# Attention with routed values on one core: token products four steps behind the turned tiles, ranks before mixed values

## The chip, the cores and the metric

The kernel runs on one core of a Trainium2 chip. The metric is the device time of one execution in microseconds (us), the median of several runs. The engines have the names of the profile: PE (TensorE, matmul) with PEld (its weight loads), DVE (VectorE), ACT (ScalarE), POOL (GpSimd) and SP (SyncE, which here only issues DMAs). Each engine runs its own list of instructions in order, and engines wait for one another on semaphores.

## The reference

The input x has 2 sequences of 2048 tokens with 256 features, in float32. Two blocks follow each other, each added to its input:

```python
x = x + rnn(layernorm(x))        # h = tanh(x Wi' + bi + h Wh' + bh), token after token
x = x + attention(layernorm(x))
# attention, with h = 8 heads of 64 and e = 5 experts:
q, k = x @ Wq, x @ Wk
gl_v = (x @ Ws).reshape(b, t, 8, 5)
wv = topk_mask(gl_v, 2) * sigmoid(gl_v)
xv = einsum('btd,edk->btek', x, Wv)
v = einsum('bthe,btek->bhtk', wv, xv)
attn = softmax(q * 64**-0.5 @ k.T) @ v
mask_o = topk_mask((x @ Wd).reshape(b, t, 8, 5), 2)
out = einsum('bthe,bthk,ekd->btd', mask_o, attn, Wo)
```

## The kernel before

**The recurrence** comes first. Each sequence is cut into 64 pieces of 32 tokens that run side by side (128 partitions), so it takes 32 steps and a warm-up. The states stand with features on the partitions. `back_to_rows(s)` (L1014) turns the states of step s to rows of tokens in a bank of `mx_ps`, VectorE adds x (`add_row`, L729) and measures the row for the second norm (`measure`, L735). 20 of the 32 rows are turned beside the recurrence (`AT_ONCE`), 12 after it.

**The stretch between recurrence and attention** is what the change is about. It has 16 steps j, one for each pair of rows s = 2j, 2j + 1 (that is one tile of 128 tokens of each sequence). The parts are:

- ScalarE normalises the rows (`normalise(s)`, L1297), GpSimd having worked out scale and offset (`normalisers`, L588) in four parts of 8 rows.
- TensorE turns pair j to features on partitions (`transpose_pair`, L975, into `av` or `sum_ps` by turns), and ScalarE copies it to `x2_t` (L1317).
- `token_products(t)` (L1084), t = 0 to 31, two for each j, multiplies a tile with the weights of the expert values and of both sets of gate logits (400 columns). The product stands in bank `s_ps[t % 2]`. ScalarE's `tokens(t)` (L1301) takes it out in three copies: an exponential of the value logits to `gates`, the logits, and the expert values to `tok_sb`, which SyncE stores to memory (L443).
- `project(key)` (L858) makes 512 keys or queries of the first pair of heads. Seven of them belong to this stretch (`FIRST`). ScalarE keeps each in two forms.
- `maximum(m)`, m = 0 to 17 here, is a product of queries with keys on TensorE (L872) into `mx_ps`, of which VectorE takes the row maxima (L641). TensorE's maximum m waits until VectorE has done m - 1 (`mx_free`). The maxima of one unit give the shift of its exponentials.
- The top two of five experts are found by ranks, in seven groups of tiles (`ROUTED`). VectorE's `compare(n)` (L784) makes four comparisons of logits, after the copies of the group's tokens (`tok_out`) and after GpSimd has counted the ranks of the group before (`ranked`). GpSimd's `count_ranks(n)` (L498) subtracts and adds them in eight instructions. `sigmoids(n)` (L795) and `choose(n)` (L800) on VectorE end in `gates`.
- GpSimd's `values(t, part)` (L517) mixes the expert values of two tiles with the gates, in four parts: two multiplications, a wide addition, two narrow ones. Eight t belong to the first pair of heads. It reads `xv_c`, loaded again by SyncE (`load_values`, L378).

In these 16 steps the token products of tile pair j - 1 stand in step j, directly behind the turning of pair j. The first maximum stands in step 5, and from there one a step (`MAXIMA_BESIDE`); two in step 14, two in step 15 with a third between the last products, and four behind everything. VectorE's order has the compares between the maxima at fixed numbers m. GpSimd's order is written in L616: after rank group 0 the values t = 0 and 1, then rank group 1, rank group 2, values 2, rank group 3, values 3, rank group 4, values 4, rank group 5, values 5, rank group 6.

**The attention** runs 32 units (4 pairs of heads by 2 sequences by 4 blocks of 512 queries), each of 16 steps g (128 keys), two steps a block. For each g: ScalarE puts the shift into a pair of banks (`seed`), TensorE adds scores, ScalarE takes the exponential to `probs` (6 buffers, `PBUF`), TensorE multiplies with the values (`product`, L908, which for tile j waits for `v_ready`), VectorE and GpSimd add up the low and the high half for the denominators (`add_low`, `add_high`, L572). An exponential waits until the additions of the step six back are done. In the first unit GpSimd's list also has values 6 and 7 in steps 8 to 15 (L626), in later units the values of the next pair in steps 0 to 7, and `mix` of the outputs in steps 9 to 14. The first unit begins with `spread_shift(0)`, which waits for the last maximum, the last projection and the last token copies.

SyncE's list (L433 to L452) has two stores of x1 and the weights of the next pair, then 16 steps: stores of token values, between them the third and fourth store of x1 (steps 1 and 3), a wait until all rows are turned back (step 5), and the loads of `xv_c`.

Of the kernel before, what the change touches and what calls it, by code (L numbers as in the profile page):

```python
# [61 lines left out]
MAXIMA_BESIDE = [(0,), (1,), (2,), (3,), (4,), (5,), (6,), (7,), (8,), (9, 10), (11, 12, 13)]  # L62
# [89 lines left out]
def layer(nc, x, wi_t, wh_t, bi, bh, wq, wk, w_tok, wo, out):  # L152
# [5 lines left out]
    with ExitStack() as ctx:  # L158
# [207 lines left out]
        with nc.Block() as block:  # L366

            @block.sync
            def _(sp):
# [65 lines left out]
                load_weights(1)  # L435
                for j in range(JT):
                    if j in (1, 3):
                        store_rows1(2 + j // 2)
                    if j == 5:
                        sp.wait_ge(back, L)  # L440
                    for t in (B * j, B * j + 1):
                        sp.wait_ge(tok_out, 3 * t + 3)
                        sp.dma_start(xv_dram[t % B, t // B], tok_sb[:, t % TOKBUF, :]).then_inc(xv_stored[t % TOKBUF], 16)  # L443
                    for t in {5: (0, 1), 6: (2,), 9: (3,), 10: (4,), 14: (5,)}.get(j, ()):
                        load_values(t)
                    if j == 14:
                        sp.dma_start(wo_sb[:, 0:2, :], wo[0:2 * P].rearrange("(c p) d -> p c d", p=P)).then_inc(wo_in, 16)
                        sp.dma_start(wo_sb[DH:P, 2, :], wo[2 * P:XV]).then_inc(wo_in, 16)
# [33 lines left out]
            def _(pool):  # L482
# [133 lines left out]
                for n, ts in enumerate(((0, 1), (), (2,), (3,), (4,), (5,), ())):  # L616
                    count_ranks(n)
                    for t in ts:
                        for part in range(4):
                            values(t, part)  # L620
                for g in range(STEPS + BLOCK):
# [4 lines left out]
                    if u == 0:  # L626
                        if j >= 8:
                            values(4 + j // 4, j % 4)
                    elif u <= NU - NCH and j < 8:
                        values(((u - 1) // NCH + 1) * (JT // 2) + 2 * ((u - 1) % NCH) + j // 4, j % 4)  # L630
# [7 lines left out]
            def _(eng):  # L638
# [173 lines left out]
                compare(0)  # L812
                for m in range(UNIT + EARLY):
                    if m in (2, 4, 6, 8):
                        compare(m // 2)
                    elif m == 11:
                        compare(5)
                    maximum(m)
                    if m in (0, 2, 4, 6, 8):
                        sigmoids(m // 2)  # L820
                    elif m == 11:
                        sigmoids(5)
                    if m in (2, 4, 6, 8):
                        choose(m // 2 - 1)
                    elif m == 11:
                        choose(4)
# [24 lines left out]
            def _(pe):  # L851
# [241 lines left out]
                for j in range(JT):  # L1093
                    rows = list(range(AT_ONCE + 4 * j, min(AT_ONCE + 4 * j + 4, L)))
                    pe.wait_ge(norm2, 2 * j + 2)
                    if j >= 2:
                        pe.wait_ge(tp2_out, DC * (j - 1))
                    transpose_pair(j, j, x_sb, tk, tp2)
                    for s in rows[0:2]:
                        back_to_rows(s)  # L1100
                    if j and j % 4 == 0:
                        project(("k", 0, j // 4 - 1))
                        project(("q", 0, j // 4 - 1))
                    if j == 0:
                        for s in rows[2:4]:
                            back_to_rows(s)
                    else:
                        token_products(B * (j - 1))
                        for s in rows[2:4]:
                            back_to_rows(s)  # L1110
                        if j == JT - 1:
                            project(FIRST[-1])
                        for m in MAXIMA_BESIDE[j - 5][0:1] if 5 <= j else ():
                            maximum(m)
                        token_products(B * (j - 1) + 1)
                        for m in MAXIMA_BESIDE[j - 5][1:2] if 5 <= j else ():
                            maximum(m)
                token_products(B * (JT - 1))
                maximum(MAXIMA_BESIDE[-1][2])
                token_products(B * (JT - 1) + 1)  # L1120
                for m in range(14, UNIT + EARLY):
                    maximum(m)
# [50 lines left out]
            def _(act):  # L1173
# [140 lines left out]
                for j in range(JT):  # L1314
                    act.wait_ge(tp2, j + 1)
                    for k in range(DC):
                        a(x2_t[:, k, :, j * P:(j + 1) * P].rearrange("p b (s c) -> p b s c", s=2),  # L1317
                          tk[j % 2][:, 2 * k * P:2 * (k + 1) * P].rearrange("p (s b c) -> p b s c", s=2, b=B),
                          ACT.Copy).then_inc(tp2_out, 1)
                    if j and j % 4 == 0:  # L1320
                        keep(("k", 0, j // 4 - 1))
                        keep(("q", 0, j // 4 - 1))
                    for b in range(B if j else 0):
                        tokens(B * (j - 1) + b)
                        if b == 0 and j == JT - 1:
                            a(ident_r[:], ident[:], ACT.Copy).then_inc(ident_copied, 1)
                            keep(FIRST[-1])
                    for s in range(2 * j + 4, min(2 * j + 6, L)):
                        normalise(s)
                for b in range(B):  # L1330
                    tokens(B * (JT - 1) + b)
# [62 lines left out]
```

## Time and profile before

| | us |
|---|---|
| median of 3 runs | 1588.06 (1586.19 to 1588.36) |
| the profiled execution | 1589.12 |
| its span, first to last instruction | 1587.2 |
| PE busy | 1511.8 |
| POOL busy | 1314.5 |
| ACT busy | 1237.8 |
| DVE busy | 1070.7 |
| first pair turned after the recurrence (PE) | at 119.50 |
| first `spread_shift` (PE) | at 220.40 |

Times in the timeline are counted from the first instruction. The mean granted clock of TensorE over the span is 0.988 of full speed. Busy times are averages over stages that have different limits; the recurrence, the stretch up to 220 us and the attention are to be read apart.

### The profile page before, as it was taken

Reading aid. Unit: us, or ns where it says so; the run is one execution under the profiler, and the core shown is the slowest. Engines: PE = TensorE matmul, PEld = TensorE weight load, DVE = VectorE, ACT = ScalarE, POOL = GpSimd, SP = SyncE. Lnnn points to the kernel's source line nnn. Section 1 sums busy time; section 2 is a strip of 40 time slices with the busy share of each in tenths; the row PEclk is TensorE's granted clock in tenths of the full one; section 3 lists DMA queues with packets and bytes.
Section 4 is the critical chain, followed back from the end, with each engine's and each line's share of the span. In section 5 each row is a group of like instructions: output and inputs, shape, how many; then the busy total and the mean of one; then the engine's idle time right before and its main releaser. Section 6 shows DMA issues by size and latency. Waiting matters only on the chain.

```text
span 1587.2 us, 23365 instructions
## 1 busy us (share of the span) xinstructions
PE 1511.8 (95%) x7505; PEld 628.9 (40%) x7505; DVE 1070.7 (67%) x1417; ACT 1237.8 (78%) x1583; POOL 1314.5 (83%) x1201
## 2 busy tenths in 40 slices
PE   6979779999999999999999999999999999999997
PEld 6965333333333333333333333333333333333433
DVE  7155568777777777777777766666676677777532
ACT  3436538888888888888888888888888888888883
POOL 1025867889999999999999998888988989998766
PEclk9999979999999999999999999999999999999999
DMA  3007221011011101001111122111121101100112
GB/s 137 1 6 192 70 63 30 11 30 31 22 46 31 31 23 34 24 28 31 37 47 48 47 69 53 52 52 54 48 53 49 29 21 30 31 14 15 34 41 60
DMA packets 79689, 68.41 MB, mean 43 GB/s; under 512 B 34833, under 2 KB 74833, under 8 KB 79057
## 3 DMA queue, kind: packets, MB, share of 16 engines
q1 hardware_dynamic: 79568, 66.94, 14.9%
q8 instruction: 60, 0.98, 0.3%
q14 instruction: 61, 0.49, 0.2%
HBM read 50.55 MB, written 16.37 MB: 42 GB/s over the span
## 4 chain that ended last, share of the span: by engine, by line
PE 69%; ACT 10%; issue 4%; DVE 2%; POOL 1%; ACTq 0%; DVEq 0%
PE av L917 27%; PE s_ps L905 19%; ACT probs L1190 9%; PE mx_ps L884 8%; PE s_ps L868 7%; PE s_ps L971 2%; PE s_ps L925 2%; PE s_ps L931 2%; PE s_ps L957 1%; PE mx_ps L971 1%; DVE tops L644 1%; DVE sum_ps L672 1%; POOL sum_hi L585 1%; ACT s_ps L1218 0%; POOL mixed_o L559 0%
## 5 line engine op out<-in xcount | busy, mean ns | idle before, releaser
L644 DVE TENSOR_REDUCE tops<-mx_ps 128x2 f32<-128x1024 f32 x512 | 625.1, 1221 | 324.6 <-PE mx_ps L884 322.0
L585 POOL TENSOR_TENSOR sum_hi<-sum_hi,probs 128x512 f32<-128x512 f32 x448 | 572.8, 1278 | 104.4 <-ACT probs L1190 91.6
L1190 ACT ACTIVATE probs<-s_ps 128x1024 f32<-128x1024 f32 x512 | 497.4, 1022 | 162.6 <-PE s_ps L905 104.6
L1218 ACT ACTIVATE s_ps<-shift_t 128x1024 f32<-128x1024 f32 x510 | 515.2, 1024 | 44.9 <-DVE y L693 21.0
L905 PE MATMUL s_ps<-q_s,k_s 64*128 64x512 f32 x2048 | 491.2, 598 | 2.7 <-ACT s_ps L1218 2.3
L917 PE MATMUL av<-probs,v_sb 128*64 128x512 f32 x2048 | 490.9, 600 | 0.0
L884 PE MATMUL mx_ps<-k_hi,q_hi 64*128 64x512 f32 x1024 | 294.8, 572 | 19.8 <-DVE tops L644 18.6
L672 DVE TENSOR_TENSOR sum_ps<-probs,sum_ps 128x512 f32<-128x512 f32 x416 | 287.3, 691 | 35.5 <-ACT probs L1190 16.1
L905 PEld LDWEIGHTS s_ps<-q_s,k_s 64*128 64x128 f32 x2048 | 179.8, 185 | 158.8 <-ACT s_ps L1218 112.7
L917 PEld LDWEIGHTS av<-probs,v_sb 128*64 128x64 f32 x2048 | 132.7, 136 | 250.1 <-issue 232.7
L884 PEld LDWEIGHTS mx_ps<-k_hi,q_hi 64*128 64x128 f32 x1024 | 96.1, 184 | 339.9 <-DVE tops L644 230.1
L559 POOL TENSOR_TENSOR mixed_o<-o_rows,chosen 128x640 f32<-128x640 f32 x128 | 158.6, 1261 | 10.4 <-issue 4.9
L529 POOL TENSOR_TENSOR mixed_v<-xv_c,gates 128x640 f32<-128x640 f32 x128 | 158.7, 1261 | 6.4 <-DVE gates L805 5.2
L298 POOL TENSOR_TENSOR sm<-st 128x8 f32<-128x8 f32 x4 | 0.8, 210 | 106.6 <-DVE st L737 106.6
L536 POOL TENSOR_TENSOR mixed_v<-mixed_v 128x512 f32<-128x512 f32 x64 | 82.4, 1288 | 0.5
L570 POOL TENSOR_TENSOR acc<-acc,mixed_o 128x640 f32<-128x640 f32 x48 | 74.5, 1551 | 0.2
L565 POOL TENSOR_TENSOR acc<-acc,mixed_o 128x640 f32<-128x640 f32 x48 | 74.2, 1546 | 0.2
L868 PE MATMUL s_ps<-xn_t,w_odd 128*64 128x512 f32 x256 | 62.4, 608 | 3.0 <-ACT probs L1190 0.4
L868 PE MATMUL s_ps<-xn_t,w_even 128*64 128x512 f32 x256 | 61.3, 604 | 2.5 <-ACT probs L1190 0.4
L1264 ACT ACTIVATE h_t<-s_ps,bias 128x128 f32 (+1 forms) x86 | 26.8, 363 | 38.0 <-PE s_ps L1009 38.0
L542 POOL TENSOR_TENSOR v_sb<-mixed_v 128x256 f32<-128x256 f32 x64 | 48.8, 762 | 4.2
L585 POOL TENSOR_TENSOR sum_hi<-probs 128x512 f32<-128x512 f32 x32 | 45.7, 1429 | 7.8 <-ACT probs L1190 7.8
(133 smaller groups left out, 1165.4 us busy)
## 6 DMA issues: line engine op xcount, KB each, us to landing
xv_c<-xv_dram SPq DMA_DIRECT2D x64, 320.0 KB, 3.1
shift_t<-shift_dram SPq DMA_DIRECT2D x29, 512.0 KB, 5.5
xv_dram<-tok_sb SPq DMA_DIRECT2D x32, 160.0 KB, 1.8
x_sb<-x SPq DMA_DIRECT2D x4, 1024.0 KB, 8.0
x_dram<-xn SPq DMA_DIRECT2D x8, 512.0 KB, 6.5
x<-x_dram SPq DMA_DIRECT2D x32, 128.0 KB, 2.4
out<-y SPq DMA_DIRECT2D x64, 64.0 KB, 2.3
acc_dram<-acc SPq DMA_DIRECT2D x4, 640.0 KB, 3.5
```

Of the source, the lines that this page charges most:

```text
L529: linked(e.tensor_tensor(mixed_v[:, j], xv_c[t % 3][:, j].unsqueeze(1).to_broadcast([P, 2, E, DH]), gates[:, p // PAIRS, 2 * n + j, p % PA ...
L536: linked(e.tensor_tensor(m[:, :, 0:4:2, :], m[:, :, 0:4:2, :], m[:, :, 1:4:2, :], ALU.add), v_link, v_links)
L559: linked(e.tensor_tensor(mixed_o[:, j], o_rows[:, 2 * batch + j].unsqueeze(2).to_broadcast([P, 2, E, DH]), chosen[:, 2 * batch + j].unsque ...
L585: e.tensor_tensor(a, a0, x, ALU.add).then_inc(hi_added, 1)
L644: v.tensor_reduce(tops[:, u % 2, i, c, :], mx_ps[:], AX.X, ALU.max).then_inc(mx_free, 1)
L672: v.tensor_tensor(to[:], x, former, ALU.add).then_inc(lo_added, 1)
L868: ins = mm(bank_of(key)[half, :], w_pair[p % 2][:, k, 0 if what == "k" else 1, half], tokens[:, k, :], start=(k == 0), stop=(k == DC - 1))
L884: ins = mm(mx_ps[:, h, :], q_hi[u % SLOTS][HALVES[h], i * P:(i + 1) * P], k_hi[p % 2][HALVES[h], c * CH:(c + 1) * CH], start=True, stop=True)
L905: mm(s_ps[2 * pair_of(g) + h], k_s[p % 2][HALVES[h], j * P:(j + 1) * P], q_s[u % SLOTS][HALVES[h], :], start=False, stop=True, skip_group_ ...
L917: ins = mm(av[HALVES[h], :], v_sb[p % 2][:, j, h, :], probs[g % PBUF][:, h, :], start=(j == 0), stop=(j == UNIT - 1))
L1190: a(probs[g % PBUF][:], s_pair[pair_of(g)][:], ACT.Exp, scale=SCALE).then_inc(exp_done, 2)
L1218: a(s_pair[pair_of(g)][:], shift_t[u % 2][:].bitcast(F32), ACT.Copy).then_inc(seed_in, 1)
```

## The change

TensorE and ScalarE now run 20 steps instead of 16 (`JT + LAG`, `LAG = 4`). In step j, pair j is turned (j < 16) and all four of its rows are turned back at once. The projections stay at j = 4, 8 and 12, and the last key projection is at j = 16, ahead of token products. The token products and copies of tile pair j - 4 come in step j (from j = 4), each followed by at most one maximum. The maxima stand at steps given by `MAXIMA_BESIDE`, from step 5 to 19. VectorE compares, takes sigmoids and chooses behind the maxima 3, 5, 7, 9, 11 and 15, compare first. GpSimd counts rank group 1 before any values and mixes only values 0 to 3 in this stretch, one after each of rank groups 1 to 4; values 4 to 7 come in the first unit, spread over steps 0 to 13. SyncE issues all stores of x1 and waits for the turned rows before the first store of token values.

```diff
-MAXIMA_BESIDE = [(0,), (1,), (2,), (3,), (4,), (5,), (6,), (7,), (8,), (9, 10), (11, 12, 13)]
+LAG = 4
+MAXIMA_BESIDE = {5: (0, 1), 6: (2,), 7: (3,), 9: (4, 5), 10: (6,), 11: (7,), 13: (8, 9), 14: (10,), 15: (11,),
+                 16: (12, 13), 17: (14, 15), 18: (16,), 19: (17,)}
+COMPARED_AFTER = {3: 0, 5: 1, 7: 2, 9: 3, 11: 4, 15: 5}
...
+                store_rows1(2)
+                store_rows1(3)
+                sp.wait_ge(back, L)
                 for j in range(JT):
-                    if j in (1, 3):
-                        store_rows1(2 + j // 2)
-                    if j == 5:
-                        sp.wait_ge(back, L)
...
-                for n, ts in enumerate(((0, 1), (), (2,), (3,), (4,), (5,), ())):
+                for n, ts in enumerate(((), (0,), (1,), (2,), (3,), (), ())):
                     count_ranks(n)
...
                     if u == 0:
-                        if j >= 8:
-                            values(4 + j // 4, j % 4)
+                        for n in range(8 * j // 7, 8 * (j + 1) // 7) if j < 14 else ():
+                            values(4 + n // 4, n % 4)
...
-                compare(0)
                 for m in range(UNIT + EARLY):
-                    if m in (2, 4, 6, 8):
-                        compare(m // 2)
-                    elif m == 11:
-                        compare(5)
                     maximum(m)
-                    if m in (0, 2, 4, 6, 8):
-                        sigmoids(m // 2)
-                    elif m == 11:
-                        sigmoids(5)
-                    if m in (2, 4, 6, 8):
-                        choose(m // 2 - 1)
-                    elif m == 11:
-                        choose(4)
+                    if m in COMPARED_AFTER:
+                        n = COMPARED_AFTER[m]
+                        compare(n)
+                        sigmoids(n)
+                        if n:
+                            choose(n - 1)
...
-                for j in range(JT):
-                    rows = list(range(AT_ONCE + 4 * j, min(AT_ONCE + 4 * j + 4, L)))
...
+                for j in range(JT + LAG):
+                    if j < JT:
+                        rows = list(range(AT_ONCE + 4 * j, min(AT_ONCE + 4 * j + 4, L)))
+                        pe.wait_ge(norm2, 2 * j + 2)
+                        if j >= 2:
+                            pe.wait_ge(tp2_out, DC * (j - 1))
+                        transpose_pair(j, j, x_sb, tk, tp2)
+                        for s in rows:
+                            back_to_rows(s)
+                    if j and j % 4 == 0 and j < JT:
                         project(("k", 0, j // 4 - 1))
                         project(("q", 0, j // 4 - 1))
...
+                    elif j == JT:
+                        project(FIRST[-1])
+                    for b in range(B if j >= LAG else 0):
+                        token_products(B * (j - LAG) + b)
+                        for m in MAXIMA_BESIDE.get(j, ())[b:b + 1]:
                             maximum(m)
```

ScalarE's loop (L1314) has the same shape: the copy of pair j, the kept projections, the copies of the token products of pair j - 4, then the normalising of rows 2j + 4 and 2j + 5.

## Rows read from the trace of the kernel before

**Rows 1.** The page, its first part: busy time, share of the span, instructions.

```profile
PE 1511.8 (95%) x7505; PEld 628.9 (40%) x7505; DVE 1070.7 (67%) x1417; ACT 1237.8 (78%) x1583; POOL 1314.5 (83%) x1201
```

**Rows 2.** Table of waits, 119 to 240 us: engine, line, for whom, sum, times, longest.

```profile
PE mx_ps L884 <- DVE tops L644: 15.4, 9, 8.0
```

**Rows 3.** Timeline of PE: start, length of the group (us), tile and count, idle before.

```profile
119.50 1.08 PE L978 MATMUL av<-ident,x_sb 128*128 128x128 f32 x4 [4.36 <-issue]
...
154.66 3.65 PE L868 MATMUL s_ps<-xn_t,w_even 128*64 128x512 f32 x16
...
161.66 0.60 PE L978 MATMUL sum_ps<-ident,x_sb 128*128 128x128 f32 x4
162.09 1.51 PE L1089 MATMUL s_ps<-w_tok_sb,xn_t 128*128 128x400 f32 x4
163.53 0.50 PE L884 MATMUL mx_ps<-k_hi,q_hi 64*128 64x512 f32 x2
163.96 1.61 PE L1089 MATMUL s_ps<-w_tok_sb,xn_t 128*128 128x400 f32 x4
...
175.35 0.80 PE L884 MATMUL mx_ps<-k_hi,q_hi 64*128 64x512 f32 x2 [7.99 <-DVE tops L644]
...
220.40 1.94 PE L893 MATMUL s_ps<-ident_r,shift 128*128 128x128 f32 x8 [1.64 <-DVE shift L651]
...
265.22 1.11 PE L893 MATMUL s_ps<-ident_r,shift 128*128 128x128 f32 x8
```

**Rows 4.** Timeline of DVE.

```profile
122.46 0.41 DVE L731 TENSOR_TENSOR xn<-mx_ps,x_sb 128x256 f32<-128x256 f32 x1
...
123.12 0.41 DVE L731 TENSOR_TENSOR xn<-mx_ps,x_sb 128x256 f32<-128x256 f32 x1
...
142.72 1.16 DVE L792 TENSOR_TENSOR above<-logit 128x512 f32<-128x512 f32 x2 [10.55 <-ACT tok_sb L1310]
...
150.97 1.22 DVE L644 TENSOR_REDUCE tops<-mx_ps 128x2 f32<-128x1024 f32 x1
...
172.57 0.69 DVE L792 TENSOR_TENSOR above<-logit 128x256 f32<-128x256 f32 x2 [11.02 <-POOLq L509]
...
174.09 1.21 DVE L644 TENSOR_REDUCE tops<-mx_ps 128x2 f32<-128x1024 f32 x1
...
200.53 2.06 DVE L792 TENSOR_TENSOR above<-logit 128x256 f32<-128x256 f32 x2
...
205.14 0.45 DVE L797 TENSOR_SCALAR gates<-gates 128x160 f32<-128x160 f32 x1
...
207.72 1.21 DVE L644 TENSOR_REDUCE tops<-mx_ps 128x2 f32<-128x1024 f32 x1
```

**Rows 5.** Timeline of POOL: one `values`, one rank group, the first rank group.

```profile
143.50 5.06 POOL L505 TENSOR_TENSOR rank<-rank,above 128x512 f32<-128x512 f32 x4 [4.48 <-DVE above L792]
...
178.30 2.47 POOL L529 TENSOR_TENSOR mixed_v<-xv_c,gates 128x640 f32<-128x640 f32 x2 [0.27 <-POOL rank L505]
...
183.90 2.83 POOL L505 TENSOR_TENSOR rank<-rank,above 128x256 f32<-128x256 f32 x4
...
188.97 2.47 POOL L529 TENSOR_TENSOR mixed_v<-xv_c,gates 128x640 f32<-128x640 f32 x2 [0.27 <-POOL rank L505]
```

**Rows 6.** Windows: busy us (instructions) of each engine, then PEclk, DMA share, GB/s.

```profile
175.00:180.00 5.00, 4.65 (x12) 2.64 (x13) 3.97 (x7) 0.85 (x4) 4.34 (x8) 0.55 0.00 0
...
218.00:220.00 2.00, 0.76 (x2) 0.25 (x2) 1.20 (x1) 0.00 (x0) 0.00 (x0) 0.50 0.14 51
...
590.00:630.00 40.00, 39.56 (x188) 14.12 (x186) 29.03 (x34) 34.90 (x39) 39.58 (x34) 1.00 0.14 37
```

**Rows 7.** The page, DMA issues: count, KB each, median us to landing.

```profile
xv_dram<-tok_sb SPq DMA_DIRECT2D x32, 160.0 KB, 1.8
...
x_dram<-xn SPq DMA_DIRECT2D x8, 512.0 KB, 6.5
```

**Rows 8.** ACT's exponentials 1, 12, 13; the page's group of POOL's additions.

```profile
229.56 1.02 ACT L1190 ACTIVATE probs<-s_ps 128x1024 f32<-128x1024 f32 x1 [2.26 <-PE s_ps L905]
...
259.79 1.94 ACT L1190 ACTIVATE probs<-s_ps 128x1024 f32<-128x1024 f32 x2 [0.40 <-issue]
...
L585 POOL TENSOR_TENSOR sum_hi<-sum_hi,probs 128x512 f32<-128x512 f32 x448 | 572.8, 1278 | 104.4 <-ACT probs L1190 91.6
```

More of the change, by code:

```diff
@@ L1091, in token_products @@
                     last.then_inc(tok, 1)
-                for j in range(JT):
-                    rows = list(range(AT_ONCE + 4 * j, min(AT_ONCE + 4 * j + 4, L)))
[L1095 to L1101, printed above, removed]
+                for j in range(JT + LAG):
[8 more added lines that the diff above has]
+                    if j and j % 4 == 0 and j < JT:
                         project(("k", 0, j // 4 - 1))
                         project(("q", 0, j // 4 - 1))
[L1104 to L1113, printed above, removed]
-                            maximum(m)
[L1115 to L1122, printed above, removed]
+                    elif j == JT:
[3 more added lines that the diff above has]
+                        for m in MAXIMA_BESIDE.get(j, ())[b:b + 1]:
+                            maximum(m)
                 pe.wait_ge(ident_copied, 1)
@@ L1313, in _ @@
                     normalise(s)
[L1314 to L1320, printed above, removed]
+                for j in range(JT + LAG):
+                    if j < JT:
+                        act.wait_ge(tp2, j + 1)
+                        for k in range(DC):
+                            a(x2_t[:, k, :, j * P:(j + 1) * P].rearrange("p b (s c) -> p b s c", s=2),
+                              tk[j % 2][:, 2 * k * P:2 * (k + 1) * P].rearrange("p (s b c) -> p b s c", s=2, b=B),
+                              ACT.Copy).then_inc(tp2_out, 1)
+                    if j and j % 4 == 0 and j < JT:
                         keep(("k", 0, j // 4 - 1))
                         keep(("q", 0, j // 4 - 1))
[L1323 to L1327, printed above, removed]
+                    elif j == JT:
+                        keep(FIRST[-1])
+                        a(ident_r[:], ident[:], ACT.Copy).then_inc(ident_copied, 1)
+                    for b in range(B if j >= LAG else 0):
+                        tokens(B * (j - LAG) + b)
                     for s in range(2 * j + 4, min(2 * j + 6, L)):
                         normalise(s)
-                for b in range(B):
-                    tokens(B * (JT - 1) + b)
                 act.wait_ge(stored, 16 * 4 * B)
```

## The prediction

> **What bounds the kernel now.** I read the page first, for the engines' shares: TensorE is busy for 95% of the span [rows 1], and in the long loop over the units no other view shows it waiting for much. So a change outside that loop pays only where TensorE stands still outside it. The table of waits for the stretch before the loop comes next: TensorE waited 15.4 us for VectorE's reductions, of which one wait is 8.0 us [rows 2]. TensorE's timeline then gives the place: the first maximum after 167 us starts at 175.35 with that wait ahead of it [rows 3]. VectorE's timeline gives the cause: its `compare` at 172.57 had stood 11.02 us for GpSimd, which had to finish `ranked` for the former group [rows 4]. GpSimd's timeline shows what it did meanwhile: mixing values, 5.60 us for one `values(t)` (178.30 to 183.90), and only then counting ranks, 4.8 us a group [rows 5]. In the old order two `values` (11.2 us) stand between rank groups 0 and 1, and that is the 11.02. The last view is the granted clock: 0.55 of full speed in the 5 us around the stall's end and 0.50 at 218 to 220 us, where only maxima with pauses are left, so TensorE enters the attention loop at its lower level, 1.2 GHz [rows 6].
>
> The stretch to compare runs from the first turned pair at 119.50 to the first `spread_shift` at 220.40: 100.9 us [rows 3].
>
> **TensorE's work in it does not change.** From steady iterations [rows 3]: a turned pair 0.43 us (161.66 to 162.09), one tile's token products 1.44 (162.09 to 163.53), one maximum 0.43 (163.53 to 163.96), a key and a query projection together 3.6 (3.65 for 16 products, each next one queued behind). In all 16 x 0.43 + 32 x 1.44 + 18 x 0.43 + 7 x 1.8 + 24 single transposes at the pair's rate (2.6) = 76 us. So at most some 25 us are to be had in this stretch, and what follows asks how many of them the new order takes. I follow the new loop, step j by step j; all times in us.
>
> **The first four steps (j = 0 to 3)** hold no token products any more, only pairs and the twelve rows turned back. VectorE needs 0.66 a row (122.46 to 123.12) [rows 4] and each row's bank waits for it: twelve rows from 121.1 last until about 129.3, with the waits for pairs between. Before, token products filled these gaps. Pair 4 ends at 129.5, the two projections at 133.1, token products 0 and 1 at 136.0. TensorE loses about 3 us here against full work. The rows turned back end earlier, so the second half of the norms no longer holds anybody: ScalarE normalises tile rows 16 and on from step 6 (about 144), and GpSimd has their normalisers long before.
>
> **SyncE's queue.** The two stores of x1 and the wait for all 32 rows now stand ahead of the first store of token values. By 131 the queue is through; token tile 0 is ready at about 135, so nobody queues behind that wait. Each token store lands in 1.8 and a store of x1 in 6.5 at the median [rows 7]; ScalarE wants the first buffer again at tile 4, at about 142. Priced at nothing; if the x1 stores still filled the DMA engines, 1 or 2 us.
>
> **Steps 5 to 11.** Step 5 takes 0.43 + 2 x 1.44 + 2 x 0.43 = 4.2 (ends 140.2), steps 6 and 7 take 3.74 each (147.8), step 8 with projections 6.9 (154.6). The first compare starts when token tile 7 is copied, at 148.5. It, one reduction and the reciprocals took 8.25 in the old run (142.72 to 150.97) [rows 4], so 7.1 without the reduction: done at 155.6, before maximum 4 at 156.9. Rank group 0 takes GpSimd about 8.6 (5.06 for its first four subtractions and additions, scaled by 4.8/2.83 from the smaller group) [rows 5]: done near 157.5. Compare 1 then comes after maximum 5, at 160, and finds ranks ready. From here the cycle is: compare 1.5 if GpSimd only counts ranks (172.57 to 174.09), 3.5 if GpSimd is mixing (200.53 to 205.14 less one reduction of 1.14), then sigmoids and choice 2.6 (205.14 to 207.72) [rows 4]. GpSimd: ranks 4.8, then one `values` 5.6, 10.4 in a cycle.
>
> Ranks 1 end at 165.7, `values(0)` at 171.3, ranks 2 at 176.1, `values(1)` 181.7, ranks 3 186.8, `values(2)` 192.4, ranks 4 197.2, `values(3)` 202.8, ranks 5 208.1. Compares start at 160.1, 167.3, 178.9, 188.2 and 200.4 (groups 1 to 5): none waits for a rank group of 11 us any more; the slack to `ranked` is 1.4 to 3.2.
>
> **What is late next** is VectorE itself: while it works through compare, sigmoids and choice (3.5 + 2.6 = 6.1), the next reduction stands behind them, and TensorE may issue one maximum but not the one after. That costs 0.6 at maximum 7 (ready 165.1), 2.3 at maximum 11 (186.0), 2.4 at maximum 13 (195.0) and 2.8 at maximum 17 (206.8): 8 us instead of the 15.4 of [rows 2]. Step by step TensorE is at 166.5 (j = 11), 173.4, 177.6, 181.4, 187.4, 195.4, 199.2, 202.5, and with the last tile's products at 208.7 (j = 19). Its three copies end at 209.5 (0.8, an estimate for 0.45 and two short ones), and the spread waits for them. The old tail, where the last four maxima ran alone and VectorE paced them, is gone. **The first spread is then issued at 209.6 instead of 220.40: 10.8 us gained.**
>
> A rule bears on the 3.5. The rows say that two-input compares beside GpSimd's multiplications take 3.5 instead of 1.5 [rows 4]. The Trainium skill ("SBUF — State Buffer", "SBUF: two separate sides") says that VectorE with two SBUF inputs and GpSimd take one shared pair of ports by an exclusive lock for a whole instruction, and the loser blocks. The trace agrees in direction, with these 2 us.
>
> **The clock.** The first scores ran at 0.50: `spread_shift` 1.94 for 8 products against 1.11 at 265.22 [rows 3]. Spread, scores, second spread, its copy and scores 1 follow one another until exponential 1 ends at 230.58 (229.56 + 1.02) [rows 8], 10.2 after the spread. With halved TensorE pieces I make that 6.1: exponential 0 ends at +3.0, the copy of the shift at +4.0, scores 1 at +4.95. So up to 4.1 more, if TensorE arrives at its upper level. By my reckoning TensorE has three pauses of 2.3 to 2.8 in its last 25 us and works between them; before, its last 10 us were maxima and pauses alone. I take 2.7 of 0 to 4.1. **Sum: 10.8 + 2.7 = 13.5.**
>
> **Half of the first pair's values in the first unit (u = 0).** `values(4)` to `values(7)` now run on GpSimd between its additions of high halves, two of them as before and two more. Per step that is 1.28 + 22.4/14 = 2.9, against 2.75 a step between exponentials 1 and 12 [rows 8]. GpSimd falls behind slowly, and the bounds are: nothing if the cover holds, and a stall of ScalarE if an exponential finds its buffer six steps back not yet added. Worked through from the last rank group (ends 215): `values(4)` 221.5, addition 6 at 236, `values(6)` at 241, `values(7)` at 250.5, addition 13 at 253. Exponentials 12 and 13 started at 259.79 [rows 8], now at about 245; they need additions 6 and 7 (236 and 238). The token product of tile 12 needs `values(6)` near 251. The smallest margin is 6 to 9 us, and steps 14 and 15 hold no values. Price zero. SyncE loads `values(7)`'s tokens once `values(4)` is done (221.5), 20 us ahead of its use. VectorE's late sigmoids and choices at g = 2 and 6 run beside more of GpSimd's work than before: 0 to 1, taken as 0.
>
> **Own time.** The profiled execution took 1589.12 (span 1587.2), 1.1 above the median of the runs, 1588.06. The sum gives 1575.6 for the former and **1574.6** as the median. No edit touches the loop after the first unit, so I expect its pace unchanged.
>
> **Rivals.**
> A. The forecast, 1574.6: chance 0.60.
> B. The clock gives nothing. The steps of rows turned back are thin work for TensorE (under half busy from 124.5 to 129.5); if it falls to 1.2 GHz there, the projections at 129.5 cost 2 more; and if the pauses near the end drop it again, the 2.7 are lost. For it: 0.55 and 0.50 in [rows 6]; against: the pauses are far below 8 us. 1588.06 - 10.8 + 2 = 1579.3: chance 0.17.
> C. The old stall lives on in small. Groups 3, 4 and 5 have only 1.4 to 3.2 of slack to `ranked`; if each of a group's four compares waits out one whole multiplication (5.60 for one `values` holds two of them, about 1.25 each), a compare takes 6.0 instead of 3.5, VectorE is late by 2.5 a group, 7.5 in all, and TensorE with it. 1574.6 + 7.5 = 1582.1. Against: no compare in the old run took over 3.5. Chance 0.08. The lock that the Trainium skill tells of, taken at its worst, would give this case.
> D. VectorE's four waits are half of my 8 us, because compares fall where GpSimd counts ranks, and the clock stays up: 10.8 + 4 + 3.5 = 18.3, so 1569.8: chance 0.12.
> E. Slower: GpSimd's backlog decides. Its place is the first unit, its work 15 x 1.28 + 22.4 + 4.8 (the last ranks) = 46 us against 16 x 2.75 = 44, and at 590 to 630 us it is busy for 39.58 of 40 [rows 6], so a backlog taken along is not worked off. It decides once GpSimd is more than about 9 us later than I reckon; each further us stops ScalarE and TensorE. It would have to be 22.5 late to eat the gain; at 26 late 1591. Against: that lateness has no source in any row. Chance 0.03, a third of it within 0.2%.
>
> **How the numbers follow.** A change of 0.2% (3.2 us) is about what a measurement of this kernel tells from none. A, B, C and D are all faster by more: 0.97; same 0.01; slower 0.02. Range 1568 to 1581: it holds A, B and D and leaves out most of C and E, plus a part of A's error.
>
> **What the new profile would show.** No wait of VectorE for GpSimd's `ranked` over 3 us; TensorE's idle for reductions before the first spread about 8 us, in four waits at maxima 7, 11, 13 and 17; the first spread near 209.6, and at 1.1 (upper level) or 1.9 (lower); maxima starting near 138; additions of the first unit back to back on GpSimd with no ScalarE wait for them; the loop from the second unit to the end as long as before. Wrong would be: the first spread after 214; ScalarE waiting for GpSimd's additions; or a unit after the first longer than its twin.

## The result

| | us |
|---|---|
| kernel before, median of 8 runs | 1587.01 (1586.19 to 1588.36) |
| changed kernel, median of 8 runs | 1582.74 (1578.65 to 1584.33) |
| ratio | 0.9967, 95% interval 0.9955 to 0.9979 |
| profiled execution, its span | 1581.35, 1579.4 |

The change made the kernel 4.3 us faster. 13.5 were forecast, and 1582.74 lies above the range of 1568 to 1581.

TensorE's timeline of the changed kernel: the first pair, four maxima with their waits, a tile's products behind two of them, and the first spreads.

```profile
116.64 1.09 PE L976 MATMUL av<-ident,x_sb 128*128 128x128 f32 x4 [3.83 <-issue]
...
163.23 0.50 PE L882 MATMUL mx_ps<-k_hi,q_hi 64*128 64x512 f32 x2 [1.20 <-DVE tops L649]
...
184.29 0.50 PE L882 MATMUL mx_ps<-k_hi,q_hi 64*128 64x512 f32 x2 [2.24 <-DVE tops L649]
...
194.26 0.80 PE L882 MATMUL mx_ps<-k_hi,q_hi 64*128 64x512 f32 x2 [2.56 <-DVE tops L649]
194.99 2.79 PE L1087 MATMUL s_ps<-w_tok_sb,xn_t 128*128 128x400 f32 x4
...
206.81 0.50 PE L882 MATMUL mx_ps<-k_hi,q_hi 64*128 64x512 f32 x2 [1.79 <-DVE tops L649]
207.24 2.68 PE L1087 MATMUL s_ps<-w_tok_sb,xn_t 128*128 128x400 f32 x4
210.87 1.94 PE L891 MATMUL s_ps<-ident_r,shift 128*128 128x128 f32 x8 [0.95 <-ACT tok_sb L1296]
```

The 7.99 us wait of [rows 3] is gone. The stretch from the first pair to the first spread is 210.87 - 116.64 = 94.2 us instead of 100.9: 6.7 gained, not 10.8. The four waits stand where they were forecast (maxima 7, 11, 13, 17). But behind the third and fourth the four products of a tile last 2.79 and 2.68 us; the same two groups take 1.61 where the clock stays up (the run with filled waits, below).

The windows of the changed kernel say why (columns as in [rows 6]): the clock falls to 0.50 at the third wait, rises, falls again at the fourth, and is still down in the first unit. Behind the second wait, of 2.24 us, it did not fall.

```profile
186.00:190.00 4.00, 4.00 (x15) 1.35 (x14) 3.00 (x5) 2.17 (x9) 3.76 (x5) 1.00 0.12 41
190.00:194.00 4.00, 1.71 (x6) 0.68 (x4) 3.90 (x6) 1.10 (x5) 3.69 (x6) 1.00 0.23 82
194.00:196.00 2.00, 1.74 (x4) 0.97 (x5) 1.11 (x2) 0.00 (x0) 1.49 (x5) 0.50 0.00 0
...
200.00:205.00 5.00, 5.00 (x16) 2.30 (x14) 4.72 (x8) 1.76 (x8) 3.97 (x7) 1.00 0.18 66
205.00:207.00 2.00, 0.21 (x3) 0.19 (x2) 1.72 (x3) 0.66 (x3) 1.61 (x4) 1.00 0.76 209
207.00:210.87 3.87, 2.92 (x7) 0.99 (x5) 1.63 (x3) 0.66 (x3) 0.00 (x0) 0.58 0.42 146
210.87:214.00 3.13, 3.13 (x12) 2.25 (x12) 1.38 (x4) 0.00 (x0) 2.61 (x4) 0.50 0.55 159
```

VectorE's timeline of the changed kernel: one compare, its sigmoids and choice with the next reduction, then the late sigmoids and choice at g = 2.

```profile
177.54 1.87 DVE L797 TENSOR_TENSOR above<-logit 128x256 f32<-128x256 f32 x2
179.33 0.83 DVE L797 TENSOR_TENSOR wh_sb<-logit 128x128 f32<-128x128 f32 x1
180.08 0.79 DVE L797 TENSOR_TENSOR above<-logit 128x64 f32<-128x64 f32 x1
180.79 0.23 DVE L802 TENSOR_SCALAR gates<-gates 128x160 f32<-128x160 f32 x1
...
183.02 1.21 DVE L649 TENSOR_REDUCE tops<-mx_ps 128x2 f32<-128x1024 f32 x1
...
227.52 1.01 DVE L802 TENSOR_SCALAR gates<-gates 128x160 f32<-128x160 f32 x1
228.57 1.15 DVE L803 RECIPROCAL gates<-gates 128x160 f32<-128x160 f32 x1
229.76 1.23 DVE L809 TENSOR_SCALAR gates<-rank 128x160 f32<-128x160 f32 x1
231.03 1.27 DVE L810 SCALAR_TENSOR_TENSOR gates<-rank,gates 128x160 f32<-128x160 f32 x1
232.22 1.21 DVE L649 TENSOR_REDUCE tops<-mx_ps 128x2 f32<-128x1024 f32 x1
```

The compare takes 3.25 us with nothing ahead of it; the wait for `ranked` of [rows 4] is gone. The last four gate instructions take 4.7 us (227.52 to 232.22). Beside the last two of them GpSimd runs an addition of high halves and the wide addition of `values(5)`:

```profile
229.61 1.28 POOL L590 TENSOR_TENSOR sum_hi<-sum_hi,probs 128x512 f32<-128x512 f32 x1
230.84 1.28 POOL L541 TENSOR_TENSOR mixed_v<-mixed_v 128x512 f32<-128x512 f32 x1
```

The same four of the kernel before took 2.96, and beside its last two GpSimd stood idle (up to 241.92, 3.81 us):

```profile
237.00 1.22 DVE L797 TENSOR_SCALAR gates<-gates 128x160 f32<-128x160 f32 x1
238.25 1.15 DVE L798 RECIPROCAL gates<-gates 128x160 f32<-128x160 f32 x1
239.43 0.24 DVE L804 TENSOR_SCALAR gates<-rank 128x160 f32<-128x160 f32 x1
239.71 0.32 DVE L805 SCALAR_TENSOR_TENSOR gates<-rank,gates 128x160 f32<-128x160 f32 x1
239.96 1.22 DVE L644 TENSOR_REDUCE tops<-mx_ps 128x2 f32<-128x1024 f32 x1
```

```profile
241.92 2.69 POOL L585 TENSOR_TENSOR sum_hi<-sum_hi,probs 128x512 f32<-128x512 f32 x2 [3.81 <-ACT probs L1190]
```

TensorE waits 1.41 us for that reduction in the changed kernel, and the kernel before has no wait there. (Its own `choose` at g = 6 met GpSimd's multiplications, and the two short instructions took 0.97 and 1.26.)

**A part that the change has nothing to do with.** The first pair is turned at 116.64 instead of 119.50, in unchanged code. Most of it comes from the first products of the kernel, 16 of them, here in the kernel before and then in the changed one:

```profile
18.15 3.75 PE L998 MATMUL s_ps<-xn_t,wi_sb 128*128 128x128 f32 x16 [0.78 <-ACT xn_t L1253]
```

```profile
17.81 2.02 PE L996 MATMUL s_ps<-xn_t,wi_sb 128*128 128x128 f32 x16 [0.79 <-ACT xn_t L1239]
```

The first products of the next kind start at 22.97 and at 20.56: 2.4 of the 2.86 us are there by then. The products last nearly twice as long in one execution as in the other, though the granted clock reads 1.00 for this stretch in both profiles, so these rows do not show why. It goes with the execution and not with the kernel: the changed kernel's second profile has 3.75 us there, and the kernel before with a part of the change (below) has 2.02. The 25 runs of the kernel before that stand beside the first five kernels fall into two groups, near 1586.6 and 1588.5. So spans of single profiles are not compared below, but two pieces of them (the rest, behind B, is 1313.5 to 1314.0 us in all 14 profiles): A, first pair to first spread, and B, first spread to the products of block g = 16 (one and the same instruction group in each kernel; 273.19 in the kernel before).

| kernel | A | B | A + B | clock at the first spread |
|---|---|---|---|---|
| before | 100.9 | 52.8 | 153.7 | 0.50 |
| before, again | 101.0 | 52.9 | 154.0 | 0.50 |
| changed | 94.2 | 54.8 | 149.1 | 0.50 |
| changed, again | 94.7 | 49.5 | 144.1 | 1.00 |

A + B of the changed kernel's first profile against before: 4.6 us, and the medians differ by 4.3.

### The profile page after: what moved, and what is told of

Read it like the earlier page. It is cut to its first block, busy times and chain, and to the rows that moved or that the text cites. A ratio compares the mean times of both kernels' runs of the same rounds, so it can differ in the third digit from the quotient of the medians.

```text
span 1579.4 us, 23365 instructions
## 1 busy us (share of the span) xinstructions
PE 1509.8 (96%) x7505; PEld 626.1 (40%) x7505; DVE 1071.1 (68%) x1417; ACT 1238.1 (78%) x1583; POOL 1315.2 (83%) x1201
## 4 chain that ended last, share of the span: by engine, by line
PE 71%; ACT 10%; issue 3%; DVE 2%; POOL 0%; ACTq 0%; DVEq 0%
PE av L915 28%; PE s_ps L903 19%; ACT probs L1176 9%; PE mx_ps L882 9%; PE s_ps L866 7%; PE s_ps L969 2%; PE s_ps L923 2%; PE s_ps L929 2%; PE s_ps L955 1%; DVE tops L649 1%; PE mx_ps L969 1%; DVE sum_ps L677 1%; ACT s_ps L1204 0%; ACT acc_t L1235 0%; POOL sum_hi L590 0%
## 5 line engine op out<-in xcount | busy, mean ns | idle before, releaser
L564 POOL TENSOR_TENSOR mixed_o<-o_rows,chosen 128x640 f32<-128x640 f32 x128 | 158.5, 1260 | 10.2 <-issue 4.7
L1087 PE MATMUL s_ps<-w_tok_sb,xn_t 128*128 128x400 f32 x128 | 51.8, 534 | 0.0
```

Of the source, the lines that this page charges most:

```text
L564: linked(e.tensor_tensor(mixed_o[:, j], o_rows[:, 2 * batch + j].unsqueeze(2).to_broadcast([P, 2, E, DH]), chosen[:, 2 * batch + j].unsque ...
```

## The experiments

Each was timed in five rounds beside the kernel before on the same chip (the last four on a second chip); the ratio is against that. The pieces A and B come from one profiled execution of each kernel.

**The changed kernel and the kernel before, once more.** No edit.

> The changed kernel once more, for its spread and a second trace. Theory (clock): its times fall in two groups some 5 us apart, near 1578.7 and 1583.8, and the faster ones have a mean granted clock of 0.994 or more, because TensorE then keeps its upper level between the wait ahead of maximum 13 and the first scores; median 1579 to 1584. Rival (early part): the spread comes from before the stretch, where the first profile of this kernel reached the first turned pair 2.86 us earlier than that of the kernel before; then this trace differs at the first turned pair and not after it.

> The kernel before as its own control. No change: ratio 1.000 within 0.1%, 1587 us. If the rival on the early part holds, its first turned pair stands 1 to 3 us away from 119.50 in this trace; the stretch from there to the first spread is 100.9 us again.

Changed: 1580.25 (1574.36 to 1581.97), ratio 0.9954 [0.9939, 0.9969]. Before: 1588.41, ratio 1.0003 [0.9994, 1.0012]. Of 14 runs of the changed kernel, nine have a mean clock of 0.991 and lie at 1581.4 to 1584.3; five have 0.994 to 0.996 and lie at 1574.4 to 1578.9. This profile is one of the latter. Its first pair stands at 119.34. The clock is at its lower level behind maximum 13 here too, and longer (0.50 from 198 to 202 us), but it stays up behind maximum 17 and when the spread comes:

```profile
214.02 1.08 PE L891 MATMUL s_ps<-ident_r,shift 128*128 128x128 f32 x8 [0.95 <-ACT tok_sb L1296]
...
216.09 1.11 PE L891 MATMUL s_ps<-ident_r,shift 128*128 128x128 f32 x8
```

B falls from 54.8 to 49.5. So two things spread the times: about 2.4 us from the start of the kernel, in both kernels, and about 5 from the clock at the start of the attention, in the changed one alone: the kernel before was at 0.987 to 0.989 in all runs. The rival explained a part of the spread, not the most of it. The two causes make more groups than the two expected: near 1584.0, 1581.6 and 1578.8, and one run at 1574.36. That one is 4.4 below its neighbours and not 2.4; its mean clock of 0.996 is that of the kernel with filled waits below, but it has no trace. That the five faster runs had the clock up at the spread is shown by a trace for one of them, and inferred from the mean clock for the rest.

**Gate work ahead of the first unit.**

```diff
+                choose(5)
                 compare(6)
+                sigmoids(6)
+                choose(6)
...
-                    if g == 2:
-                        sigmoids(6)
-                        choose(5)
-                    elif g == 6:
-                        choose(6)
```

> The changed kernel with the last sigmoids and choices of VectorE (groups 5 and 6) moved from g = 2 and g = 6 to where VectorE stands idle ahead of the first unit. Theory (contention in the first unit): the block at g = 4 comes 1.7 us and that at g = 8 another 1.3 us earlier against the first spread, 3 us off the changed kernel, if no new wait for the ranks holds the next maximum. Rival (the loop absorbs such waits): below 0.5 us.

1580.09, ratio 0.9958 [0.9945, 0.9971]: no gain over the changed kernel. The waits at g = 4 and 8 went, as the theory has it, but `choose(6)` now stood 2.16 us for the last rank group, with the first reductions of the unit behind it:

```profile
215.46 0.24 DVE L809 TENSOR_SCALAR gates<-rank 128x160 f32<-128x160 f32 x1 [2.16 <-POOLq L514]
215.74 1.28 DVE L810 SCALAR_TENSOR_TENSOR gates<-rank,gates 128x160 f32<-128x160 f32 x1
216.94 1.21 DVE L649 TENSOR_REDUCE tops<-mx_ps 128x2 f32<-128x1024 f32 x1
```

TensorE stood 2.75 us for that reduction, and the clock fell behind it (0.50 from 220 to 222 us), so that the next eight products took 3.23 us instead of 1.94:

```profile
218.21 0.50 PE L880 MATMUL mx_ps<-k_hi,q_hi 64*128 64x512 f32 x2 [2.75 <-DVE tops L649]
218.64 3.23 PE L864 MATMUL s_ps<-xn_t,w_odd 128*64 128x512 f32 x8
...
225.44 1.94 PE L864 MATMUL s_ps<-xn_t,w_odd 128*64 128x512 f32 x8
```

A is 92.9 and B 51.5, 2.0 more than the changed kernel has with the clock up at the spread. The "if" of the expectation was not met; the run with the late gate work moved, below, avoids this wait.

**TensorE's waits filled.** Products into `av`, which nothing reads before it is started anew; the first wait is for the copy out of it.

```diff
+                def fill(n):
+                    pe.wait_ge(tp2_out, DC * (JT - 1))
+                    for _ in range(n):
+                        mm(av[:], w_tok_sb[:, 0, 0:P], x2_t[:, 0, 0, 0:CH], start=True, stop=True, skip_group_check=True)
...
+                            fill({13: 2, 17: 2}.get(m, 0)) if m in (13, 17) else None
                             maximum(m)
+                fill(1)
```

> The changed kernel with TensorE products that nobody reads put into its waits: two ahead of maximum 13, two ahead of maximum 17, one ahead of the first spread (about 0.9 us each at the upper level). Theory (clock): the granted clock stays at 1.00 from 194 us to the loop, the spread takes 1.1 us instead of 1.94, and all runs fall together near 1578 us, 4 to 6 us faster than the slower group of the changed kernel. Rival (clock is off the path): same time or up to 1 us slower for the extra products.

1574.94 (1574.39 to 1577.49), ratio 0.9928 [0.9916, 0.9941], 3 us below the expected 1578. All runs have 0.996 or 0.997 of the clock; the spread takes 1.08 us. Maxima 13 and 17 with what stands around them, and the window from 190 us to the spread:

```profile
191.66 1.88 PE L1094 MATMUL av<-xn_t,w_tok_sb 128*128 128x512 f32 x4
194.40 0.50 PE L882 MATMUL mx_ps<-k_hi,q_hi 64*128 64x512 f32 x2 [0.86 <-DVE tops L649]
194.83 1.61 PE L1087 MATMUL s_ps<-w_tok_sb,xn_t 128*128 128x400 f32 x4
...
203.52 1.88 PE L1094 MATMUL av<-xn_t,w_tok_sb 128*128 128x512 f32 x4
206.40 0.50 PE L882 MATMUL mx_ps<-k_hi,q_hi 64*128 64x512 f32 x2 [1.00 <-DVE tops L649]
206.83 1.61 PE L1087 MATMUL s_ps<-w_tok_sb,xn_t 128*128 128x400 f32 x4
```

```profile
190.00:209.39 19.39, 17.45 (x51) 7.69 (x49) 15.68 (x22) 5.17 (x24) 14.80 (x22) 1.00 0.28 93
```

A is 92.5 and B 49.4, against 94.2 and 54.8. TensorE does more work and the kernel is faster: the clock is on the path. This is the experiment that separates the clock from everything else, since nothing was changed on another engine and TensorE's own order only gained the unread products.

**The GpSimd part of the change alone**, on the kernel before: its lines 616 and 627, 628 as in the change, nothing else.

> The kernel before with the GpSimd part of the change alone: rank group 1 ahead of any values, one values after each of rank groups 1 to 4, values 4 to 7 spread over steps 0 to 13 of the first unit. Theory (the 8 us wait was values ahead of ranks): VectorE's wait of 11.02 us for the ranks goes, TensorE's 7.99 us with it, the first spread comes 5 to 8 us earlier, about 1581. Rival (the order of TensorE's token products is what gives the gain, the wait only moves): under 2 us.

1579.62 (1577.54 to 1580.84), ratio 0.9946 [0.9933, 0.9959]. A is 90.2: this part alone gives 10.7 us there, more than the 5 to 8 expected and more than the whole change. The tail is the old one, four maxima alone, and the clock is 0.50 at the spread (B 55.2), so it ends no worse than the changed kernel.

**The changed kernel with GpSimd's old order.**

```diff
-                for n, ts in enumerate(((), (0,), (1,), (2,), (3,), (), ())):
+                for n, ts in enumerate(((0, 1), (), (2,), (3,), (4,), (5,), ())):
...
-                        for n in range(8 * j // 7, 8 * (j + 1) // 7) if j < 14 else ():
-                            values(4 + n // 4, n % 4)
+                        if j >= 8:
+                            values(4 + j // 4, j % 4)
```

> The changed kernel with GpSimd's old list (values 0 and 1 between rank groups 0 and 1, six values in the stretch, two in the first unit). Theory: VectorE waits about 9 us for the ranks again in compare 2, behind maximum 7, and the kernel is 4 to 8 us slower than the changed one, 1586 to 1590. Rival (the turning four steps ahead is enough cover): within 2 us of the changed kernel.

1584.18 (1582.96 to 1585.78), ratio 0.9975 [0.9967, 0.9984]. The long wait is back (VectorE stands 13.07 us for the ranks, TensorE's longest for a reduction is 7.6 us), A is 102.1, longer than before the change. Its gain over the kernel before comes from B, 48.6, with the clock up at the spread. The median lies 1.4 above the first median of the changed kernel and 3.9 above the second, under the 4 to 8 expected of it (each against its own rounds' kernel before: 0.9975 beside 0.9967 and 0.9954): in A the difference is 7.4 to 7.9, and the clock gives part of it back.

**Values 4 and 5 kept in the stretch**: in the changed kernel, GpSimd's list `((), (0,), (1,), (2,), (3,), (4,), (5,))` and the old lines for the first unit.

> The changed kernel with values 4 and 5 kept in the stretch, behind rank groups 5 and 6, and values 6 and 7 in steps 8 to 15 as before. Theory (the values moved into the first unit cost there by sharing with VectorE's late sigmoids and choice): the block at g = 4 comes 1 to 1.7 us earlier against the first spread, but rank group 6 or the values behind it start the unit late; in all within 2 us of the changed kernel. Rival (the move is what makes room): 3 us or more slower, since values 5 ends some 10 us after the first spread.

1578.51 (1573.78 to 1581.59), ratio 0.9938 [0.9922, 0.9954]. A 94.6, B 48.6. With the clock up in both, B is 0.9 shorter than in the changed kernel's second profile (49.5). That single-profile difference is what the move costs there; the rival, 3 us or more slower, is refuted: the move makes no room that was needed.

**One maximum between compare and sigmoids.**

```diff
                     if m in COMPARED_AFTER:
-                        n = COMPARED_AFTER[m]
-                        compare(n)
+                        compare(COMPARED_AFTER[m])
+                    if m - 1 in COMPARED_AFTER:
+                        n = COMPARED_AFTER[m - 1]
                         sigmoids(n)
```

> The changed kernel with one maximum of VectorE's put between each compare and the sigmoids and choice behind it. Theory (TensorE's four late waits are VectorE's 6 us blocks of gate work ahead of a reduction, and these waits bring the clock down): TensorE's waits before the first spread fall from 7.8 us to 2 or 3, the clock stays up, and the stretch from the first turned pair to the first spread falls from 94.2 to 87 to 90 us: 1574 to 1577. Rival (VectorE's and GpSimd's total is the bound there): the waits move to other maxima and the stretch stays over 93.

1577.77 (1576.64 to 1580.12), ratio 0.9939 [0.9926, 0.9952]. A is 92.1, 2 to 2.5 better, but short of the 87 to 90: the waits became six shorter ones, 7.0 us in all (longest 1.7) instead of 7.8 in four. Two more us were waited ahead of the spread. So the rival is right about the sum (the waits moved and hardly shrank), though the stretch did not stay over its 93. The theory is wrong about the clock: it did not stay up. It was 0.86 of full speed in 190 to 200 us (0.83 in the changed kernel), 0.93 in the next 5, and 0.50 again soon after the spread.

**One line on the kernel before.**

```diff
-                for n, ts in enumerate(((0, 1), (), (2,), (3,), (4,), (5,), ())):
+                for n, ts in enumerate(((), (0,), (1,), (2,), (3,), (4,), (5,))):
```

> The kernel before with one line of GpSimd's list changed: rank group 1 ahead of any values, then one values (0 to 5) behind each of rank groups 1 to 6; TensorE, ScalarE, SyncE, VectorE and the first unit as in the kernel before. Theory: all of the change's gain in the stretch is this line; the stretch is 90.2 us as in the run with the GpSimd part alone, and the first unit is 2 us shorter than there (its last blocks of values gone), so 1576 to 1579. Rival (the values moved into the first unit are needed to make room): 1581 or more, with GpSimd late at the unit's start.

1577.12 (1575.6 to 1578.77), ratio 0.9937 [0.9923, 0.9951]. A 90.1, B 53.2: 2.0 less in B than with the values moved (55.2), both at the lower clock. This one line gives more than the whole change: 10.0 us against the kernel before of its own rounds, where the change gave 4.3 and, the second time, 6.6 (that interval overlaps this one).

**The same, waits filled.**

```diff
                 for m in range(14, UNIT + EARLY):
+                    if m > 14:
+                        fill(1)
                     maximum(m)
+                fill(2)
```

> The former kernel with TensorE products that nobody reads: one ahead of each of maxima 15, 16 and 17 and two ahead of the first spread, where TensorE waited 1.3 and 1.6 us. Theory (clock): the granted clock stays at 1.00, exponential 1 ends 4 us earlier against the first spread, 1571 to 1573. Rival (products in the waits only delay the maxima): no gain over the former kernel.

1573.19 (1572.69 to 1573.76), ratio 0.9911 [0.9897, 0.9924]. A 89.6, B 48.7. Against the kernel without filled waits the median is 3.9 lower and A + B 5.0. Two windows of the kernel without filled waits, then of this one, which stands some 2 us later in the same work:

```profile
200.00:206.00 6.00, 1.79 (x6) 0.66 (x6) 3.92 (x4) 0.00 (x0) 3.78 (x4) 0.86 0.41 110
206.00:212.00 6.00, 5.08 (x18) 3.49 (x18) 2.25 (x6) 0.98 (x1) 4.27 (x8) 0.50 0.08 31
```

```profile
200.00:206.00 6.00, 5.47 (x16) 1.83 (x14) 4.05 (x4) 0.66 (x3) 5.42 (x7) 1.00 0.35 105
206.00:212.00 6.00, 5.73 (x29) 3.15 (x27) 3.58 (x7) 0.81 (x1) 2.88 (x5) 1.00 0.21 59
```

**And the late gate work moved, without the wait for ranks**: `choose(5)` and `sigmoids(6)` ahead of the unit, `choose(6)` at g = 2.

> The former kernel with choose(5) and sigmoids(6) of VectorE ahead of the first unit and choose(6) at g = 2 instead of g = 6. Theory (contention in the first unit): the waits of TensorE for reductions at g = 4 and g = 8 fall from about 1.2 to under 0.3 us together, 1 us faster. Rival: they are absorbed, same time.

1571.14 (1569.98 to 1573.66), ratio 0.9903 [0.9887, 0.9918]. B is 47.2, 1.5 less, and no wait of TensorE for a reduction is left at g = 4 and 8. It has the lowest median of this study (its interval overlaps that of the kernel without the gate work moved), with nothing of the change but the order of ranks and values.

**The four steps with the clock held.**

> The changed kernel with values 4 and 5 kept in the stretch and with the unread products in TensorE's waits. Against ranks_first_filled it differs only in the four steps between turning and token products (and the places of the maxima), both with the clock held up. If the four steps cost through the clock alone, both stand within 1 us. If they cost by themselves (TensorE's thin first steps, 1.4 us idle there, and VectorE's later gate work), this one is 2 to 3 us slower, 1574.

1575.49 (1573.5 to 1576.19), ratio 0.992 [0.9906, 0.9934]. A 92.5 against 89.6, B 48.6 against 48.7. The 92.5 is that of the other filled kernel with the four steps, and 89.6 is near the 90.0 to 90.2 of the kernels without them. So the four steps, with the places of the maxima and VectorE's and SyncE's orders that go with them, cost 2.9 us by themselves, and nothing after the spread. The medians differ by 2.3.

| kernel | A | B | A + B | clock at the first spread | median |
|---|---|---|---|---|---|
| gate work ahead | 92.9 | 51.5 | 144.4 | 1.00, then 0.50 | 1580.09 |
| filled waits | 92.5 | 49.4 | 142.0 | 1.00 | 1574.94 |
| GpSimd part alone | 90.2 | 55.2 | 145.4 | 0.50 | 1579.62 |
| GpSimd's old order | 102.1 | 48.6 | 150.7 | 1.00 | 1584.18 |
| values kept | 94.6 | 48.6 | 143.1 | 1.00 | 1578.51 |
| one maximum between | 92.1 | 53.1 | 145.3 | 1.00, then 0.50 | 1577.77 |
| one line | 90.1 | 53.2 | 143.3 | 0.50 | 1577.12 |
| one line, filled | 89.6 | 48.7 | 138.3 | 1.00 | 1573.19 |
| one line, filled, late gates moved | 90.0 | 47.2 | 137.2 | 1.00 | 1571.14 |
| values kept, filled | 92.5 | 48.6 | 141.1 | 1.00 | 1575.49 |

## Why the prediction was wrong

**The order of ranks and values: right.** The 11.02 us wait of [rows 4] came from values ahead of ranks. It is not the 11.2 us of two `values`, though: VectorE began to wait at 161.55, GpSimd still mixed until 167.64 and then counted until 172.4, so 6.1 us of it are values and 4.8 ranks. That the figures agree is chance; the wait goes because GpSimd stood idle from 151.5 to 156.69 and could have counted then (compare 1 had ended at 153.1). Removing it alone gives 10.7 us in A. By chance this is nearly the 10.8 that I gave for both parts together. GpSimd in the kernel before:

```profile
156.69 2.47 POOL L529 TENSOR_TENSOR mixed_v<-xv_c,gates 128x640 f32<-128x640 f32 x2 [5.23 <-DVE gates L805]
...
167.64 2.81 POOL L505 TENSOR_TENSOR rank<-rank,above 128x256 f32<-128x256 f32 x4
```

**"The first spread at 209.6, 10.8 gained": wrong by 4.1.** Shifted by the 2.86 us of the early part, the changed kernel follows the working within 0.3 us up to maximum 4 (forecast 156.9, measured 153.88 + 2.86). The late waits were right in sum (8 forecast, 7.8 measured), partly by luck: 0.6 too short at maximum 7 and 1.0 too long at maximum 17. What was missing is the price of waits in clock: the lower level costs about 1.2 us on the products behind maximum 13, 1.1 behind maximum 17 and 0.3 on maximum 13 itself. TensorE would have waited for some of this anyway: with the clock held, A is 92.5, so 1.7 of the 4.1 are the clock's. The other 2.4 are there at a held clock. Of them 0.6 is the wait at maximum 7 (1.20 for 0.6), and 0.4 a slip in adding: steps 9 to 11 make 4.2 + 3.74 + 3.74 and the wait of 0.6, which is 12.3, where the working goes from 154.6 to 166.5. The rest is spread over the steps in small pieces.

**"I take 2.7 of 0 to 4.1" for the clock: the step that failed most.** In the first profile the clock gave nothing, and by their mean clock in nine of 14 runs; and it took 1.7 in A. Where it was up, B was 5.3 us shorter: 3.6 of that up to the end of exponential 1 (10.2 against 6.6 after the spread, forecast 6.1), the rest behind it, for which the working had no term. In most runs the low end of the range, 0, came true, and the choice inside it failed: [rows 3] show the clock down at 220 us after waits of 1.3 and 1.6 us, and I set my own forecast waits of 2.3 to 2.8 us against it as harmless, because they were "far below 8 us". Rival B had this mechanism at 0.17, with 1579.3; it lacked the lower clock inside the stretch and the first unit's price.

**"Price zero" for the values in the first unit: wrong by 0.9 to 2.0.** GpSimd's backlog went nearly as worked out (`values(7)` done 43.4 us after the spread, forecast 40.9): no exponential waited for its additions, and rival E is refuted. But I had put VectorE's late gate work beside it at 0 to 1 and taken 0. At the upper clock it costs 0.9 (49.5 against 48.6), at the lower 2.0 (55.2 against 53.2). Here the profile shows instructions of 0.24 and 0.32 us becoming 1.23 and 1.27 beside GpSimd's two additions.

**The exclusive pair of ports.** The Trainium skill ("SBUF — State Buffer", "SBUF: two separate sides") says that a VectorE instruction with two SBUF inputs, or in a 2-port mode, and one of GpSimd that reads SBUF exclude each other for a whole instruction. The late gate work agrees in length: each of the two short ones, of which the second has two inputs, grew to about one addition of GpSimd (1.28 us). Rival C used it in the wrong place: the compares behind the first took 1.6 to 3.3 us in the stretch, none 6.0. That 1582.1 is close to the measured median is no merit of C.

**The base.** The kernel before has a median of 1587.01 over 8 runs and not 1588.06 over 3; 1.05 us of the miss in absolute time is that. The sum of what was measured: 6.7 in A, less 2.0 in B, is 4.6 before rounding, where the medians say 4.3. Against the 13.5 that leaves 8.9: 4.4 for the clock (2.7 taken in B and not had, 1.7 lost in A), 2.0 for the first unit, 2.4 for the working at a held clock, and rounding.

**What the four steps are worth.** Taken as a whole, the part of the change that turns tiles four steps ahead, with its places of maxima and its order of VectorE, costs 2.9 us in A at a held clock and 4.0 to 4.5 as it stands (94.2 and 94.7 against 90.2). I had priced its thin first steps at 3 us, and still credited the whole gain to both parts, because I never worked out the GpSimd part alone. What it gives back is the clock: some of its runs enter the attention at the upper level, where the kernels with the old tail did not in any profile unless their waits were filled. That the four maxima alone at the end are the reason is argued and not tested by itself.

What stays open: why the clock fell at the end of the stretch in nine runs of 14 and not in the others, with the same instruction order and waits. The two profiles have the same waits (2.56, 1.77 to 1.79 and 0.95 us) and differ in when the levels change: the first fall is longer in the one, and the second is missing there.

## What to carry to other kernels

Where a profile shows a long wait, price the smallest edit that removes it by itself before the change around it; here one line gave 10.8 us of the stretch and the rest of the change took some of it back. A wait of TensorE can cost its own length and then the clock, as 2.56 and 1.79 us did here: give the waits near a dense stage their own term at the lower level, or fill them. And work moved to an engine that "has time" is to be read beside the engine that shares with it, instruction by instruction.

## What the runs showed of the hardware

Waits of TensorE of 1.3 to 2.6 us, a few us apart, were followed by its lower level (0.50) in this kernel, but not each time: behind the wait of 2.24 us at maximum 11 the clock read 1.00 in the changed kernel and fell in the run with the gate work ahead (the tile's products took 3.03 us). Products that nobody reads, put into such waits, kept it at 1.00: 5 products saved 5.3 to 7.8 us of the median in the changed kernel and 3.9 in the kernel with one line changed. The first 16 products of the kernel took 2.02 or 3.75 us from one execution to the next, worth 2.4 us, with a granted clock of 1.00 on record in both cases. VectorE's short gate instructions of 0.24 and 0.32 us took up to 1.23 and 1.27 beside GpSimd's additions.
